# Attention and gated FFN on one core: a PSUM ring without skipped places, a new order of transfers at both ends, results taken from PSUM, and weight scales made on GpSimd

## The chip, the cores and the metric

The kernel runs on one core of one Trainium2 chip. The metric is the device time of an execution in microseconds (us), as the median of several runs; lower is better. The five engines of the core are called PE (TensorE, matmuls), DVE (VectorE), ACT (ScalarE), POOL (GpSimd) and SP (SyncE, which here only issues transfers). "DMA" is the core's 16 transfer engines.

## The reference

The program is an attention over 16 sequences, followed by a gated FFN whose weights are quantized to three values, and a residual.

```python
# x: (16, 256, 512) = (B, C, T); 16 heads of 16
Q, K, V = (proj(Wq), proj(Wk), proj(Wv))        # einsum('oc,bct->bto'), then split in heads
att = jnp.einsum('bhqd,bhkd->bhqk', Q, K) * (1.0 / math.sqrt(Dh)) + b[0]
att = att * m + (1.0 - m) * NEG_INF             # m: mask over the key positions
y = jnp.einsum('bhqk,bhkd->bhqd', softmax(att), V)      # back to (B, C, T)

def ternary_quant(w_fp32, g=64):
    w = w_fp32.astype(jnp.bfloat16)
    w_g = w.reshape(-1, g)
    scale = jnp.clip(jnp.mean(jnp.abs(w_g), axis=-1, keepdims=True), 1e-08, None)
    q = jnp.clip(jnp.round(w_g / scale), -1, 1)
    return w + jax.lax.stop_gradient((q * scale).reshape(w.shape) - w)

gate, up = jnp.split(jnp.einsum('bsd,hd->bsh', y, ternary_quant(w_gate_up)), 2, axis=-1)
h = jax.nn.silu(gate) * up                      # 2048 wide
return x + jnp.einsum('bsh,dh->bsd', rms_norm(h), ternary_quant(w_proj))
```

## The kernel before

**Attention.** It goes batch by batch (NB = 16). A batch has 32 **units**: four groups of four heads, eight units to a group. In a unit PE makes two *max* matmuls of 128x512 scores (`mx`, L842), of which DVE takes the row maximum (`neg_max`, L646), and two *score* matmuls of the group before the last one (`sc`, L815) with the maximum already subtracted by extra rows of the operand; ACT takes their Exp (`probs`, L543). Every second unit PE multiplies the probabilities by V (`av_ps`, L852). Since the scores lag the maxima by two groups, the last two groups' scores are made in a **drain** of 16 units after the last batch. A group's maxima have to come back as operand rows: PE turns them (L747), ACT copies (L536), POOL splits them into a leading part and a rest (`split_max`, L450 and L452), and SP loads them into rows of the operand tile `qk_even` or `qk_odd` (`load_max`, L340, four transfers). Some units carry a further job, called a **turn** (the table `TURNS`): the turning of maxima, the projections of the next batch's Q and K (units 3, 5, 13, 15; L732), the turning of the results `y` (units 19, 21, 25, 26; L751) and the projection of V (units 23, 27; L741).

**The ring.** All matmuls but those by V write into seven PSUM banks used in turn (`RING = 7`). Before a matmul writes, PE waits for whoever reads the bank's last use (`bank_free`). The places come from one table for all batches; so that a batch's uses end on a whole round, five places are skipped (`SKIP_AFTER = (3, 5, 13, 15, 23)`), and uses that do not happen in the first and last batch keep their places too. A skip means that the next uses find the bank of six uses back, not of seven.

**Weights.** In every batch three chunks of 128x512 of the FFN's weights are quantized: ACT casts them three times (`wb` bf16, `wsign`, `wmag`; L555, at the units of `CAST_AT`), DVE makes the group sums `wabs` (L662, `SUM_AT`), `wscale` (L667), `wlimit` (L671) and the comparison `wbig` (L675, `COMPARE_AT`), and POOL multiplies in four steps (`weights`, L462 to L468). SP stores the result to `wgu_d` and `wp_d`. After the third chunk POOL splits the next x (`split_x`, L431 and L433, into `xh` and `xl`), which the turn at unit 3 of the next batch reads. POOL also splits Q and K into `parts` (L443, L445); SP stores and reloads these.

**SP** is one queue in program order: an issue that waits holds all behind it. Its body per batch: `load_max` of the batch before, x, the stores of `parts` and the `load_max` of groups 0 and 1 in the order of `TURNS`, the reloads of Q and K, `load_max` of group 2, the next weights, y, and the quantized weights. In the last batch the FFN's weights are fetched by transposing transfers instead (`turn_gate`, `turn_up`, `turn_proj`).

**FFN.** It begins after a barrier of all engines (L127): 8 pairs of sequences, each 16 steps `f` of gate and up matmuls (L1154) and the projection of the step before (L1140, accumulated in four banks `out_ps`). POOL adds the squares of `h` (L986). At the end of a pair ACT copies the four banks to `raw` (L1020), PE sums the squares over partitions (L1126), DVE and POOL make the inverse root (L1086, L997), and DVE scales and adds the residual (L1094); one 1 MB transfer stores the pair (L948). For all but the last pair this lies under the next pair's matmuls.

Of the kernel before, what the change touches and what calls it, by code (L numbers as in the profile page):

```python
# [63 lines left out]
SKIP_AFTER = (3, 5, 13, 15, 23)  # L64


def ring_order():

    order, place = [], 0
    for unit in range(NG * UNITS):  # L70
        taken = [("mx", unit, 0), ("sc", unit, 1), ("sc", unit, 0), ("mx", unit, 1)]
        if unit in TURNS:
            taken.append(("turn", *TURNS[unit]))
        for what in taken:
            order.append((what, place % RING))
            place += 1
        place += unit in SKIP_AFTER
    assert place % RING == 0
    return order


ORDER = ring_order()
BANK = dict(ORDER)


def happens(batch, what):

    if not isinstance(batch, int):
        return True
# [9 lines left out]
def last_user(batch, what):  # L99

    at = [w for w, _ in ORDER].index(what)
    while True:
        at -= 1
        if at < 0:
            at, batch = len(ORDER) - 1, batch - 1
            if isinstance(batch, int) and batch < 0:
                return None
        if ORDER[at][1] == BANK[what] and happens(batch, ORDER[at][0]):
            return batch, ORDER[at][0]

# [15 lines left out]
def attention(nc, at, shared, x, mask, wq, wk, wv, b, w_gate_up, w_proj, parts_d, bias_d, y_d, wgu_d, wp_d):  # L126
    with ExitStack() as ctx:  # L127
# [103 lines left out]
        w_step = sem("w_step")  # L231
        w_quant = sem("w_quant")
# [16 lines left out]
        def bank_of(kind, i):  # L249

            return ring[BANK["turn", kind, i]]

        def bodies(body):

            for batch in range(NB):
                body(batch, batch // 2, batch % 2, batch == 0, batch == NB - 1)

# [3 lines left out]
        def _(sp):  # L261
# [27 lines left out]

            def store_parts(batch, par, i):  # L290

                tile = 4 * batch + i - 4
                wait(sp, qk_split, tile + 1, sp_passed)
                for part in range(2):
                    sp.dma_start(parts_d[par, i // 2, HP * (i % 2):HP * (i % 2) + HP, DH * part:DH * part + DH, :],
                                 parts[:, i % 2, part, :].bitcast(F32)).then_inc(parts_out[i % 2], 16)
# [70 lines left out]
            def body(batch, half, par, first, last):  # L367
# [7 lines left out]
                for _, (kind, i) in sorted(TURNS.items()):  # L375
                    if kind == "qk" and not last:
                        store_parts(batch + 1, 1 - par, i)
                    elif kind == "max" and i in (0, 1):
                        load_max(group + i, par, i)
# [848 lines left out]
```

## Time and profile before

| | |
|---|---|
| time before, median of 3 runs | 1641.45 us (1640.27 to 1642.19) |
| the profiled execution | 1645.24 us, of it 1643.1 us span (first to last instruction) and 2.1 us around it |
| share of the span busy | PE 96%, DVE 61%, ACT 58%, POOL 41% |
| mean granted clock of TensorE | 0.976 of full speed |

The span has four parts: a start up to about 62 us in which the first batch's tiles come, the attention up to 890.46 us, its drain, and the FFN from 924.70 us. PE's 96% is an average over them; where PE waits is seen only stretch by stretch.

### The profile page before, as it was taken

To read this page: it belongs to the slowest core of one execution; us is meant where nothing else is said; L and a number is where in the kernel's file an instruction comes from. 1 tells how busy PE (TensorE), PEld (TensorE's weight loads), DVE (VectorE), ACT (ScalarE), POOL (GpSimd) and SP (SyncE) were. 2 spreads that over 40 slices of the span, in tenths; PEclk is the share of its full clock that TensorE was granted. 3 is DMA by queue.
4 is the path that set the end of the run, shared out by engine and by line. 5 is a ranking of instruction groups with operands and counts; after the bars stand their busy time and mean duration, and the time that the engine had idled before them with its cause. 6 is when DMAs were issued, how large, how long until landed. Compare 5 with 4: busy or idle time off the path is not lost. (4 is left out here: it accounts for less than half of the span.)

```text
span 1643.1 us, 24698 instructions
## 1 busy us (share of the span) xinstructions
PE 1582.5 (96%) x8332; PEld 974.7 (59%) x8332; DVE 996.8 (61%) x1709; ACT 948.9 (58%) x1861; POOL 674.0 (41%) x696
## 2 busy tenths in 40 slices
PE   5899999999999999999998899999999999999997
PEld 3344444444444444444433588888888888888885
DVE  4788998889888988899887332323232323222232
ACT  2488778777878787877877543333343333333332
POOL 2454654565445545465425233423233332323221
PEclk7799999999999999999998899999999999999998
DMA  6556544564456445654548100201010010201010
GB/s 182 144 138 170 147 130 140 161 170 127 141 152 176 132 134 149 171 147 124 131 113 190 53 26 26 65 13 52 26 51 26 23 54 0 77 0 51 0 51 26
DMA packets 126824, 159.79 MB, mean 97 GB/s; under 512 B 39264, under 2 KB 64608, under 8 KB 126720
## 3 DMA queue, kind: packets, MB, share of 16 engines
q1 hardware_dynamic: 126720, 158.49, 34.6%
q8 instruction: 54, 0.88, 0.2%
q14 instruction: 50, 0.41, 0.1%
HBM read 94.14 MB, written 56.69 MB: 92 GB/s over the span
## 5 line engine op out<-in xcount | busy, mean ns | idle before, releaser
L646 DVE TENSOR_REDUCE neg_max<-ring 128x1 f32<-128x512 f32 x1024 | 648.2, 683 | 104.2 <-PE ring L842 103.8
L543 ACT ACTIVATE probs<-ring 128x512 f32<-128x512 f32 x1024 | 558.8, 594 | 182.7 <-PE ring L815 177.9
L986 POOL TENSOR_TENSOR ssq<-ssq,sq 128x512 f32<-128x512 f32 x120 | 167.9, 1399 | 447.3 <-ACT sq L1034 447.3
L1077 DVE TENSOR_TENSOR h<-up_ps,silu 128x512 f32<-128x512 f32 x128 | 88.5, 692 | 405.8 <-PE up_ps L1154 327.7
L852 PE MATMUL av_ps<-probs,vx 128*32 128x512 f32 x2048 | 278.4, 616 | 0.3 <-ACT probs L543 0.2
L1032 ACT ACTIVATE hh<-h 128x512 fp32r<-128x512 f32 x128 | 80.9, 632 | 250.3 <-DVE h L1077 250.3
L842 PE MATMUL ring<-qk_even 50*128 50x512 f32 x512 | 204.1, 478 | 16.6 <-DMA qk_even<-parts_d 9.6
L842 PE MATMUL ring<-qk_odd 50*128 50x512 f32 x512 | 202.7, 459 | 3.3 <-ACT probs L543 0.7
L1154 PE MATMUL gate_ps<-yh,wgu 128*128 128x512 f32 x512 | 199.8, 390 | 2.3 <-PEq L127 2.3
L1140 PE MATMUL out_ps<-wp,hh 128*128 128x512 f32 x512 | 200.1, 391 | 0.4 <-DVE hl L1081 0.4
L1154 PE MATMUL gate_ps<-yl,wgu 128*128 128x512 f32 x512 | 199.7, 390 | 0.0
L1154 PE MATMUL up_ps<-yh,wgu 128*128 128x512 f32 x512 | 199.6, 390 | 0.0
L1154 PE MATMUL up_ps<-yl,wgu 128*128 128x512 f32 x512 | 199.6, 390 | 0.0
L1140 PE MATMUL out_ps<-wp,hl 128*128 128x512 f32 x512 | 199.3, 389 | 0.0
L815 PE MATMUL ring<-qk_odd 52*128 52x512 f32 x512 | 181.1, 458 | 9.8 <-DMA qk_odd<-max_p 5.0
L815 PE MATMUL ring<-qk_even 52*128 52x512 f32 x512 | 184.6, 460 | 5.7 <-DMA qk_even<-max_p 3.8
L1026 ACT ACTIVATE silu<-gate_ps 128x512 f32<-128x512 f32 x128 | 76.7, 599 | 191.8 <-PE gate_ps L1154 191.8
L842 PEld LDWEIGHTS ring<-qk_even 50*128 50x128 f32 x512 | 85.7, 194 | 148.4 <-ACT probs L543 65.2
L842 PEld LDWEIGHTS ring<-qk_odd 50*128 50x128 f32 x512 | 85.5, 187 | 138.0 <-ACT probs L543 70.4
L1081 DVE TENSOR_TENSOR hl<-h,hh 128x512 fp32r<-128x512 f32 x128 | 88.6, 692 | 88.0 <-ACT hh L1032 88.0
L443 POOL CAST parts<-qk_f 128x512 fp32r<-128x512 f32 x60 | 36.6, 610 | 238.7 <-DVE qk_f L620 126.5
L1154 PEld LDWEIGHTS gate_ps<-yh,wgu 128*128 128x128 f32 x512 | 96.3, 188 | 22.6 <-issue 2.6
(93 smaller groups left out, 2209.7 us busy)
## 6 DMA issues: line engine op xcount, KB each, us to landing
parts_d<-parts SPq DMA_DIRECT2D x120, 256.0 KB
qk_even<-parts_d SPq DMA_DIRECT2D x128, 128.0 KB
qk_odd<-parts_d SPq DMA_DIRECT2D x128, 128.0 KB
xs<-in_x_dram SPq DMA_DIRECT2D x16, 512.0 KB, 3.8
wf<-in_L_ffn_w_gate_up_dram SPq DMA_DIRECT2D x32, 256.0 KB, 2.9
qk_even<-parts_d SPq DMA_DIRECT2D x128, 64.0 KB
qk_odd<-parts_d SPq DMA_DIRECT2D x128, 64.0 KB
y_d<-y_s SPq DMA_DIRECT2D x16, 512.0 KB, 4.0
```

The lines of the kernel that those rows point to most:

```text
L543: act.activation(probs[:, k, 2 * half + odd, :], bank[:, :], ACT.Exp).then_inc(exp_done, 1)
L646: dve.tensor_reduce(out=neg_max[:, par, c:c + 1], in_=bank[:, :], axis=AX.X, op=ALU.max, negate=True).then_inc(max_done, 1)
L815: pe.matmul(ring[BANK["sc", unit, odd]][:, :], qk[gpar][rows, 1, pair, P * k:P * k + P], qk[gpar][rows, 0, pair, :], start=True, stop=True ...
L842: pe.matmul(ring[BANK[what]][:, :], qk[par][rows, 0, pair, P * q:P * q + P], qk[par][rows, 1, pair, :], start=True, stop=True).then_inc(ma ...
L852: last = pe.matmul(av_ps[32 * h:32 * h + 32, :], vx[:, par, k, GH * g + h, :], probs[:, k, h, :], start=(k == 0), stop=(k == TT - 1), tile ...
L986: pool.tensor_tensor(ssq[:, par, :], ssq[:, par, :], sq[:, f % 2, :], ALU.add).then_inc(ssq_done, 1)
L1026: act.activation(silu[:, f % 2, :], gate_ps[f % 2][:, :], ACT.Silu).then_inc(silu_done, 1)
L1032: act.activation(hh[:, f % 2, :], h[:, f % 2, :], ACT.Copy).then_inc(hh_done, 1)
L1077: dve.tensor_tensor(h[:, f % 2, :], up_ps[f % 2][:, :], silu[:, f % 2, :], ALU.mult).then_inc(h_done, 1)
L1081: dve.tensor_tensor(hl[:, f % 2, :], h[:, f % 2, :], hh[:, f % 2, :], ALU.subtract).then_inc(hl_done, 1)
L1140: last = pe.matmul(out_ps[i][:, :], part[:, f % 2, P * i:P * i + P], wp[:, f, :], start=(f == 0 and part is hh), stop=(f == FT - 1 and par ...
L1154: last = pe.matmul(bank[f % 2][:, :], wgu[:, f, side, k, :], part[par][:, k, :], start=(k == 0 and part is yh), stop=(k == KT - 1 and part ...
```

## The change

1. **Ring.** `place_banks` walks through all batches and gives each use that happens the next of the seven places; there are no skips. `BANK` is now by batch.
2. **Weights.** ACT casts only `wb` and `wsign`. POOL makes `wmag` as `wb` times `wsign`, then `wscale` and `wlimit` (`scale_w`); DVE sums from `wb` with absolute values and no longer makes the two small tiles. The third comparison moves from unit 26 to unit 28.
3. **Start.** `load_max` of group 0 is issued ahead of x of batch 2, the first two stores of `parts` for batch 1 go out from ACT's queue (after units 6 and 8), and `load_shift(1)` moves behind `load_max` of group 1.
4. **Last batch and drain.** `turn_proj` of 448 columns goes ahead of `load_max` of group 60, only `turn_gate(0, 9)` stands ahead of that of group 62, and `load_max` of group 63 follows the weights' stores; the other transposing transfers follow it.
5. **End of the FFN.** The squares of the last step are added by DVE, the sum over partitions goes to another bank between the last projections, and the results are made from PSUM: three by DVE, one by ACT and POOL. Four stores of 256 KB take the place of one of 1 MB.

```diff
-SKIP_AFTER = (3, 5, 13, 15, 23)
...
+def place_banks():
+    holder, bank_of, before = [None] * RING, {}, {}
+    for batch in range(NB + 1):
+        for unit in range(NG * UNITS):
+            uses = [("mx", unit, 0), ("sc", unit, 1), ("sc", unit, 0), ("mx", unit, 1)]
+            if unit in TURNS:
+                uses.append(("turn", *TURNS[unit]))
+            for what in uses:
+                if not happens(batch, what):
+                    continue
+                place = len(bank_of) % RING
+                bank_of[batch, what], before[batch, what] = place, holder[place]
+                holder[place] = batch, what
+    return bank_of, before
...
-        CAST_AT = [3, 4, 10, 12, 13, 14, 18, 20, 21]
+        CAST_AT = [4, 10, 12, 13, 18, 20]
         SUM_AT = [12, 15, 24]
-        COMPARE_AT = [17, 22, 26]
+        COMPARE_AT = [17, 22, 28]
...
+            def scale_w(batch, c):
+                n = CHUNKS * batch + c
+                wait(pool, w_cast, 2 * n + 2, pool_passed)
+                pool.tensor_tensor(wmag[:, c, :], wb[:, c, :], wsign[:, c, :], ALU.mult).then_inc(w_mag, 1)
+                wait(pool, w_sum, n + 1, pool_passed)
+                pool.tensor_scalar(wscale[:, c, :], wabs[:, c, :], 1.0 / QUANT, MIN_SCALE, ALU.mult, ALU.max).then_inc(w_scale, 1)
+                wait(pool, w_scale, n + 1)
+                pool.tensor_scalar(wlimit[:, c, :], wscale[:, c, :], ROUND_UP, 1.0, ALU.mult, ALU.mult).then_inc(w_limit, 1)
...
-                wait(dve, w_cast, 3 * (CHUNKS * batch + c) + 3)
-                dve.tensor_reduce(out=wabs[:, c, :], in_=wmag[:, c, :].rearrange("p (g q) -> p g q", q=QUANT),
-                                  axis=AX.X, op=ALU.add).then_inc(w_sum, 1)
+                wait(dve, w_cast, 2 * (CHUNKS * batch + c) + 1)
+                dve.tensor_reduce(out=wabs[:, c, :], in_=wb[:, c, :].rearrange("p (g q) -> p g q", q=QUANT),
+                                  axis=AX.X, op=ALU.add, apply_absolute_value=True).then_inc(w_sum, 1)
...
             def compare_w(batch, c):
+                wait(dve, w_mag, CHUNKS * batch + c + 1)
                 wait(dve, w_limit, CHUNKS * batch + c + 1)
...
+                    if batch == 0 and unit - 3 in turns and turns[unit - 3] in (("qk", 0), ("qk", 1)):
+                        store_parts(act, 1, 1, turns[unit - 3][1])
...
-            inverse(PAIRS - 1)
-            for i in range(4):
-                finish(PAIRS - 1, i)
+            dve.wait_ge(sq_done, FT * PAIRS)
+            dve.wait_ge(ssq_done, FT * PAIRS - 1)
+            dve.tensor_tensor(ssq[:, 1, :], ssq[:, 1, :], sq[:, (FT - 1) % 2, :], ALU.add).then_inc(ssq_done, 1)
+            inverse(PAIRS - 1, gate_ps[0])
...
+            for i, used in ((1, 1), (2, 2), (0, 4)):
+                dve.wait_ge(last_used, used)
+                dve.scalar_tensor_tensor(out=res[:, i, :], in0=out_ps[i][:, :], scalar=inv[:, 1, i:i + 1], in1=xt[:, i, :],
+                                         op0=ALU.mult, op1=ALU.add).then_inc(last_done[i], 1)
...
-            project(PAIRS - 1, FT - 1)
-            sum_squares(PAIRS - 1, 1)
+            pe.wait_ge(hl_done, FT * PAIRS)
+            for i in (1, 2, 3, 0):
+                if i == 3:
+                    sum_squares(PAIRS - 1, 1, gate_ps[0])
+                for part in (hh, hl):
+                    last = pe.matmul(out_ps[i][:, :], part[:, (FT - 1) % 2, P * i:P * i + P], wp[:, FT - 1, :],
+                                     start=False, stop=part is hl)
+                last.then_inc(last_used, 1)
```

The order of the instructions shows three places. The first is POOL at the end of a batch: the third chunk of the weights (`wq_81` and `wq_82` are the two scratch tiles of the products) and the split of x behind it. Before:

```order
L450 CAST max_p<-max_f 16x128
L452 TENSOR_TENSOR max_p<-max_f,max_p 16x128
L462 TENSOR_TENSOR wq_81<-wbig,wsign 128x512
L464 TENSOR_TENSOR wq_82<-wq_81,wscale 128x512
L466 TENSOR_TENSOR wq_81<-wq_82,wb 128x512
L468 TENSOR_TENSOR wq_82<-wb,wq_81 128x512
L431 CAST xh<-xs 128x512
L433 TENSOR_TENSOR xl<-xs,xh 128x512
```

Now the same place, with the line numbers of the changed kernel:

```order
L440 CAST max_p<-max_f 16x128
L442 TENSOR_TENSOR max_p<-max_f,max_p 16x128
L447 TENSOR_TENSOR wmag<-wb,wsign 128x512
L449 TENSOR_SCALAR wscale<-wabs 128x8
L451 TENSOR_SCALAR wlimit<-wscale 128x8
L461 TENSOR_TENSOR wq_81<-wbig,wsign 128x512
L463 TENSOR_TENSOR wq_82<-wq_81,wscale 128x512
L465 TENSOR_TENSOR wq_81<-wq_82,wb 128x512
L467 TENSOR_TENSOR wq_82<-wb,wq_81 128x512
L421 CAST xh<-xs 128x512
L423 TENSOR_TENSOR xl<-xs,xh 128x512
```

Three operations have come in ahead of the chunk's products, and the split of x still stands behind them. The second place is DVE in the same part of the batch, from the sum of the third chunk to the comparison. Before:

```order
L662 TENSOR_REDUCE wabs<-wmag 128x8
L646 TENSOR_REDUCE neg_max<-ring 128x1
L667 TENSOR_SCALAR wscale<-wabs 128x8
L646 TENSOR_REDUCE neg_max<-ring 128x1
L671 TENSOR_SCALAR wlimit<-wscale 128x8
L655 RECIPROCAL rsum<-ring 128x16
L657 TENSOR_TENSOR y_s<-ring,rsum 128x256
L646 TENSOR_REDUCE neg_max<-ring 128x1 x2
L675 TENSOR_TENSOR wbig<-wmag,wlimit 128x512
```

Now:

```order
L666 TENSOR_REDUCE wabs<-wb 128x8
L650 TENSOR_REDUCE neg_max<-ring 128x1 x2
L659 RECIPROCAL rsum<-ring 128x16
L661 TENSOR_TENSOR y_s<-ring,rsum 128x256
L650 TENSOR_REDUCE neg_max<-ring 128x1 x2
L659 RECIPROCAL rsum<-ring 128x16
L661 TENSOR_TENSOR y_s<-ring,rsum 128x256
L650 TENSOR_REDUCE neg_max<-ring 128x1 x4
L672 TENSOR_TENSOR wbig<-wmag,wlimit 128x512
```

The two small operations are gone, and the comparison stands four reductions and one result tile later. The third place is SP in the last batch, from the `load_max` of group 59 (the first row) to the last transfer of the attention. Before:

```order
L340 DMA qk_even<-max_p 1x8x128 x4
L340 DMA qk_odd<-max_p 1x8x128 x8
L875 DMA yf<-y_d 128x4x256 x2
L327 DMA_TRANSPOSE gu_n<-wgu_d 128x4x1152
L330 DMA_TRANSPOSE gu_n<-wgu_d 128x4x1152
L340 DMA qk_odd<-max_p 1x8x128 x4
L327 DMA_TRANSPOSE gu_n<-wgu_d 128x4x896
L330 DMA_TRANSPOSE gu_n<-wgu_d 128x4x640
L333 DMA_TRANSPOSE p_n<-wp_d 128x16x480
L406 DMA y_d<-y_s 128x4x256
L409 DMA wgu_d<-wq_82 128x512 x2
L410 DMA wp_d<-wq_82 128x512
```

Now:

```order
L324 DMA qk_even<-max_p 1x8x128 x4
L317 DMA_TRANSPOSE p_n<-wp_d 128x16x448
L324 DMA qk_odd<-max_p 1x8x128 x8
L868 DMA yf<-y_d 128x4x256 x2
L311 DMA_TRANSPOSE gu_n<-wgu_d 128x4x1152
L324 DMA qk_odd<-max_p 1x8x128 x4
L392 DMA y_d<-y_s 128x4x256
L314 DMA_TRANSPOSE gu_n<-wgu_d 128x4x1152
L397 DMA wgu_d<-wq_82 128x512 x2
L398 DMA wp_d<-wq_82 128x512
L324 DMA qk_odd<-max_p 1x8x128 x4
L311 DMA_TRANSPOSE gu_n<-wgu_d 128x4x896
```

Behind the last rows of before come the `load_max` of group 63 and two small transposing transfers; now that `load_max` has three large transposing transfers fewer ahead of it in the queue between group 62 and itself, and the transfer of 448 rows stands ahead of groups 60 and 61.

## Rows read from the trace of the kernel before

**Rows 1.** Windows: stretch, length, busy us (count) PE PEld DVE ACT POOL; clock, DMA, GB/s.

```profile
29.19:62.32 33.13, 24.71 (x59) 12.29 (x60) 22.93 (x40) 4.06 (x8) 7.30 (x10) 0.60 0.70 165
...
301.56:355.00 53.44, 52.86 (x327) 23.46 (x324) 48.02 (x87) 42.48 (x88) 28.05 (x33) 1.00 0.56 154
...
835.93:890.46 54.53, 50.14 (x276) 18.49 (x274) 46.92 (x84) 40.69 (x81) 16.78 (x20) 0.91 0.47 116
...
890.46:919.68 29.22, 21.76 (x117) 5.48 (x113) 7.80 (x15) 18.41 (x37) 12.20 (x15) 0.77 0.59 140
...
1628.14:1643.10 14.96, 3.94 (x16) 3.20 (x16) 2.90 (x5) 2.06 (x4) 2.12 (x2) 0.64 0.19 71
```

**Rows 2.** Timeline: start, us, engine, line, operation [idle before]; two steady units.

```profile
303.69 0.73 PE L815 MATMUL ring<-qk_even 52*128 52x512 f32 x2
...
304.23 2.48 DVE L646 TENSOR_REDUCE neg_max<-ring 128x1 f32<-128x512 f32 x4 [0.22 <-PE ring L842]
```

**Rows 3.** Timeline, unit 15 of that batch.

```profile
325.77 0.68 DVE L620 SCALAR_TENSOR_TENSOR qk_f<-ring,mask_b 128x512 f32<-128x512 f32 x1
...
326.30 0.50 PE L842 MATMUL ring<-qk_odd 50*128 50x512 f32 x1
...
326.51 0.52 PE L815 MATMUL ring<-qk_even 52*128 52x512 f32 x2
```

**Rows 4.** Timeline, units 25 to 27 of that batch, DVE, POOL and PE.

```profile
344.66 1.16 POOL L468 TENSOR_TENSOR wq<-wb,wq 128x512 bf16<-128x512 bf16 x1
...
344.92 0.93 DVE L667 TENSOR_SCALAR wscale<-wabs 128x8 bf16<-128x8 f32 x1
...
346.36 0.24 DVE L671 TENSOR_SCALAR wlimit<-wscale 128x8 f32<-128x8 bf16 x1
...
347.29 1.08 PE L815 MATMUL ring<-qk_odd 52*128 52x512 f32 x2
```

**Rows 5.** Timeline, from the third comparison to the turn of the next unit 3.

```profile
348.33 0.68 DVE L675 TENSOR_TENSOR wbig<-wmag,wlimit 128x512 bf16<-128x512 bf16 x1
...
349.09 1.16 POOL L462 TENSOR_TENSOR wq<-wbig,wsign 128x512 bf16<-128x512 bf16 x1 [2.52 <-DVE wbig L675]
...
349.56 2.47 DVE L646 TENSOR_REDUCE neg_max<-ring 128x1 f32<-128x512 f32 x4
...
356.40 1.28 POOL L433 TENSOR_TENSOR xl<-xs,xh 128x512 fp32r<-128x512 f32 x1
...
360.49 0.50 PE L732 MATMUL ring<-xh,w_h 128*128 128x512 f32 x1
```

**Rows 6.** Timeline of the start, POOL, SP's queue (SPq) and PE.

```profile
47.65 0.45 POOL L452 TENSOR_TENSOR max_p<-max_f,max_p 16x128 fp32r<-16x128 f32 x1
...
55.34 4.75 SPq L340 DMA_DIRECT2D qk_even<-max_p  x4
...
62.32 0.79 PE L815 MATMUL ring<-qk_even 52*128 52x512 f32 x2 [3.82 <-DMA qk_even<-max_p]
```

**Rows 7.** Timeline of the last batch, SP's queue.

```profile
843.66 2.65 SPq L340 DMA_DIRECT2D qk_even<-max_p  x4
```

**Rows 8.** Timeline of the drain.

```profile
892.76 7.43 SPq L333 DMA_TRANSPOSE p_n<-wp_d  x1
...
906.77 0.79 PE L815 MATMUL ring<-qk_odd 52*128 52x512 f32 x2 [5.01 <-DMA qk_odd<-max_p]
...
924.70 0.47 PE L1154 MATMUL gate_ps<-yh,wgu 128*128 128x512 f32 x1 [2.34 <-PEq L127]
```

**Rows 9.** Timeline of the end of the FFN.

```profile
1632.50 1.84 PE L1126 MATMUL out_ps<-ones,ssq 128*128 128x1 f32 x8 [2.25 <-ACT raw L1020]
...
1634.61 1.02 POOL L997 TENSOR_TENSOR inv<-inv,power 128x4 f32<-128x4 f32 x1 [5.37 <-DVE inv L1086]
...
1635.66 2.74 DVE L1094 SCALAR_TENSOR_TENSOR res<-raw,inv,xt 128x512 f32<-128x512 f32 x4 [1.13 <-POOL inv L997]
...
1638.43 0.39 SPq L948 DMA_DIRECT2D out_dram<-res  x1
```

More of the change, by code:

```diff
@@ L96, in happens @@
     return 1 <= batch <= NB - 1 if what[1] == "y" else 0 <= batch < NB - 1
[L99 to L109, printed above, removed]
+def place_banks():
[12 more added lines that the diff above has]
+    return bank_of, before
+BANK, BEFORE = place_banks()
 Shared = namedtuple("Shared", "wgu wp gu_n p_n yf yh yl gate_in up_in proj_in gate_cast up_cast y_in y_lead y_split y_out")
@@ L256, in bodies, with store_parts @@
                 body(batch, batch // 2, batch % 2, batch == 0, batch == NB - 1)
+        def store_parts(queue, batch, par, i):
+            wait(queue, qk_split, 4 * batch + i - 3)
+            for part in range(2):
+                queue.dma_start(parts_d[par, i // 2, HP * (i % 2):HP * (i % 2) + HP, DH * part:DH * part + DH, :],
+                                parts[:, i % 2, part, :].bitcast(F32)).then_inc(parts_out[i % 2], 16)
         block = ctx.enter_context(nc.Block())
@@ L288, in _ @@
             load_w(0)
[L290 to L296, printed above, removed]
             def store_first(i, n):
@@ L370, in body @@
                     load_max(group - 1, 1 - par, NG - 1)
-                if not isinstance(batch, int) or batch + 2 < NB:
+                if last:
+                    sp.wait_ge(w_out, 16 * CHUNKS * (batch - 1))
+                    sp.wait_ge(v_ready, 2 * NB)
+                    sp.wait_ge(k_copied, 2 * NB)
+                    turn_proj(0, D - 4 * NB)
+                if first:
+                    load_max(0, 0, 0)
+                if batch + 2 < NB:
                     wait(sp, v_ready, 2 * batch + 2, sp_passed)
@@ L375, in body @@
                 for _, (kind, i) in sorted(TURNS.items()):
-                    if kind == "qk" and not last:
-                        store_parts(batch + 1, 1 - par, i)
-                    elif kind == "max" and i in (0, 1):
+                    if kind == "qk" and not last and (i >= 2 or not first):
+                        store_parts(sp, batch + 1, 1 - par, i)
+                    elif kind == "max" and (i == 1 or i == 0 and not first):
                         load_max(group + i, par, i)
+                if first:
+                    load_shift(1)
                 if not last:
@@ L823, in step @@
                     bank_free(batch, ("turn", kind, i))
-                    bank = bank_of(kind, i)
+                    bank = bank_of(batch, kind, i)
                     if kind == "max":
@@ L841, in max_bank @@
                 bank_free(batch, what)
-                pe.matmul(ring[BANK[what]][:, :], qk[par][rows, 0, pair, P * q:P * q + P],
+                pe.matmul(ring[BANK[batch, what]][:, :], qk[par][rows, 0, pair, P * q:P * q + P],
                           qk[par][rows, 1, pair, :], start=True, stop=True).then_inc(max_scored, 1)
@@ L973, in add_squares @@
                 at_f = 9 if first else 5
-                for f in range(FT):
+                for f in range(FT if more else FT - 1):
                     if first and f + EARLY < FT:
```

113 lines of the change are left out of this document (52 added, 61 removed).

## The prediction

> **What bounds the kernel now.** I read the busy times by stretch first, because a share over the whole span says nothing of a kernel with four stages. In the FFN PE never waits until its last step, and the change leaves its loop alone; so only four places count, and [rows 1] give one line to each: the start (33.13 us, of which PE works 24.71 at a clock of 0.60), one steady batch (53.44 us, PE 52.86, DVE 48.02), the last batch (54.53 us at a clock of 0.91) with the drain behind it (29.22 us, ACT 18.41, PE 21.76 at 0.77), and the end (14.96 us, with no engine over 3.94). Then I read the timeline in each for what PE waits for.
>
> In plain units of a steady batch PE and DVE hold each other: four reductions take 2.48 us and DVE then waits 0.22 for PE [rows 2], so two units take 2.70 us, 32 units at least 43. A bank comes back after seven uses there, before and after the change, and that cycle stays. What a batch takes above it are the turns and a few waits.
>
> **The change part by part.** The sum is made against the profiled execution, 1645.24 us. That is 3.8 us above the median of 1641.45, so 3.8 goes off at the end.
>
> *Ring, steady batches.* The skip after unit 13 sets the score matmuls of unit 15 behind the copy of K: the copy ends at 326.45 and they start at 326.51, 0.21 us after the max matmul ahead of them at 326.30 [rows 3]. Unit 17 shows the same. In the new table one of the two score matmuls takes a free bank, and the one that waits for the copy comes second. I count 0.4 us a batch for both units; nothing if the second one waits as long.
>
> *Weights, steady batches.* `wscale` takes 0.93 us while POOL multiplies, and `wlimit` 0.24 [rows 4]. DVE is late by these; the two score matmuls of unit 27 take 1.08 us where they take 0.73 in a plain unit [rows 2, 4]. Those 0.35 go, with a little at the next unit: 0.5 us. In the other chunks nothing waits for DVE, so nothing is gained there. The cast that ACT loses saves nothing: ACT is busy 42.48 of 53.44. POOL gets three operations more per chunk: one product like L468, 1.16 us, and two small ones. No row shows a small one on POOL; the bounds are 0.24, what DVE took for one [rows 4], and 1.02, the smallest arithmetic step of POOL in the trace [rows 9]. I take 0.35, since they move hardly any data. Three chunks are some 5.6 us on 28.05 busy of 53.44: it fits, and of the third chunk's only the products, not these, stand behind the comparison.
>
> What does not fit is the third comparison's new place. Before, it starts at 348.33, POOL starts the products at 349.09, ends the split of x at 356.40 + 1.28 = 357.68, and PE takes that x at 360.49 [rows 5]: a slack of 2.8 us. Two units later DVE starts it after the four reductions that end at 352.03; without its own 0.6 us ahead of them, and 0.4 less for the waits that went, at about 351.0, 2.7 us later. The split then ends at 360.4 and PE can start at 360.5. But PE would now be there 0.5 earlier than before, at 360.0. So a new wait of about 0.5 us comes at unit 3 of every batch, with the projection and the rest of PE's queue behind it, DVE and ACT next. Of the 0.9 us gained about 0.4 stays. I take 0.25, because POOL's eight operations of this chain stand partly beside DVE's work. Fourteen batches: **-3.5 us**, from -13 (0.9 each, if the chain is 0.5 us shorter) to +8 (if it is 1 us longer).
>
> *Start.* The first group's maxima are split at 48.10, but `load_max` is issued from 55.34 to 60.09, behind the shift rows, x and a store of `parts`; PE gets going at 62.32 after 3.82 us of waiting [rows 6]. Now it stands ahead of them. Issued at 48.1, with 2.65 [rows 7] to 4.75 us of issue and the 2.23 from its end to PE's start, it lets PE go on at 53.0 to 55.1. PE's own work in the stretch is 24.71 us, from 29.19 to 53.9 [rows 1]. I take 54.3: **-8 us**, from -5.5 (the stores on ACT's queue or x become late, and SP has little room after that) to -9.3.
>
> *Last batch.* Here uses that do not happen keep no places any more, so nearly every matmul finds a bank of seven uses back instead of three to six. DVE is busy 46.92 of 54.53 [rows 1]; less `wscale` and `wlimit` three times it is 45.1. PE's 276 instructions would take 276/327 of 52.86, or 44.6 us, at the clock of a steady batch. Both floors are 45; I take 47: **-7.5 us**. It is bounded by -9.4 and by -4: `load_max` of group 59 is issued until 846.31, 10.4 us into the batch [rows 7], and a faster batch comes to unit 8, which needs it, at about 11; and a `turn_proj` of the kind that held SP for 7.43 us [rows 8] now stands ahead of groups 60 and 61.
>
> *Drain.* `load_max` of group 63 waits behind the same 7.43 us of `turn_proj` and goes out only at 902.95; PE waits 5.01 us for it [rows 8]. Now only one large transposing transfer and the weights' stores are near it. The 5.0 go, and with them part of the low clock: PE's matmuls run at 0.77 [rows 1]. The drain cannot be shorter than ACT's 18.41. I take **-7 us**, from -4 to -10.8. The transfers that now follow group 63 (three transposing ones of the kind shown and two small ones, about 9 us of issue) lie under the rest of the drain, which was still 17.9 us from PE's first matmul after the wait to the FFN's first.
>
> *End.* Before, PE's last work is the sum over partitions, 1.84 us at 1632.50, then the inverse on POOL (1.02), four results (2.74) and the store at 1638.43 [rows 9], 4.67 us before the end of the span. Now the sum stands between the projections, which begin at 1628.14: two of them (0.9 us), the sum (1.0 to 1.8) and the inverse (1.2 with its waits) are done at 1631.3 to 1632.1; three results at 0.69 each follow, to 1634.2. ACT's copy and POOL's addition for the fourth lie beside them. The store of a quarter of the bytes lands 3 to 4 us later: 1637.2 to 1638.2. **-5.5 us**, from -4.5 to -6.5.
>
> The sum is -8 - 3.5 - 7.5 - 7 - 5.5 = -31.5: 1613.7 for the profiled execution, **1610 us** against the median.
>
> **The rivals.** *B: the split of x is in time.* If the comparison starts half a microsecond earlier than I reckon, all 0.9 us a batch stay: 9 us more, 1601. For it speaks that all I put against it is 0.5 us; against it, that the chain's durations are all in [rows 5].
>
> *C: the transfers take back what the order gives.* At the start and in the last batch SP has no slack by [rows 6, 7], so PE waits for groups 59 or 60, and after waits its clock is lower: the last batch, at 0.91, took 50.14 us of PE time for the 44.6 us of work above [rows 1]. Half of that, 2.8 us, is my price for one fall. With the lower bounds at the start (-5.5), in the last batch (-4) and in the drain (-5), about 1619 to 1622.
>
> *P: DVE and POOL block each other.* `wscale` started at 344.92 and ended with POOL's product of 344.66 to 345.82: 0.93 us for what `wlimit`, also 128x8, does in 0.24 [rows 4]. POOL's products of the first chunk now begin later, behind three more operations, and can reach the second comparison. If DVE stands there for one product, 1.16 us, in every batch, 16 us are lost: about 1626. The Trainium skill ("SBUF — State Buffer", on the two separate sides) says that DVE with two SBUF inputs and a reading GpSimd share one port pair, held for a whole instruction, whichever starts first; by that rule the loss is real where the two meet, and the 0.93 agrees with it in size.
>
> *D, the other side: the new wait at unit 3 lowers the clock.* If PE's wait for the split of x makes the clock fall as the waits of the last batch did, each batch pays my 2.8 us: 14 x 2.8 = 39 against a gain of 31.5, so 1610 + 39, near 1649 and slower. It decides from 31.5/14 = 2.25 us a batch on. Against it: in the steady batch PE waits as long for ACT and DVE many times and has a clock of 1.00 [rows 1].
>
> **How the numbers follow.** Two executions cannot be told apart within 0.2%, 3.3 us. My forecast (1603 to 1617): 0.47. B: 0.20. C: 0.21. P: 0.05. D: 0.05. Unforeseen small: 0.02. All but D and that are faster by over 0.2%: faster 0.93, same 0.02, slower 0.05. The range goes from below B, by the bounds of start and drain, to above C and near P: 1595 to 1624.
>
> **What would show it.** Right: PE's first score matmul at 53 to 55 us; a batch of 53.0 to 53.4 us with PE waiting 0.3 to 0.8 us for `xl` at unit 3; no `wscale` on DVE; a last batch of 46 to 49 us; no wait for `max_p` in the drain and 26 to 29 us from it to the FFN; 9 to 10 us from the last projection to the end. Wrong: a batch under 52.8 us (B); PE waiting for `max_p` in batch 0 or the last one (C); a comparison longer than 1 us (P); a clock under 0.98 in a steady batch (D), or a batch longer than 53.5.

## The result, and the profile after

The changed kernel takes 1613.78 us (median of 4 runs, 1611.87 to 1619.63) against 1641.72 of before in the same comparison: a ratio of 0.9837, 95% interval 0.9811 to 0.9864. The forecast was 1610, the range 1595 to 1624. The profiled execution took 1612.86 us with a span of 1611.1: 32.4 us less than the profiled execution of before, where the sum said 31.5. Between the medians the gain is 27.9 us: the profiled execution of before lies 3.5 above its median, that of the changed kernel 0.9 below.

The stretches of the changed kernel, cut at the same events as [rows 1], with the FFN's loop added: length; busy time and count of PE, PEld, DVE, ACT and POOL; clock; DMA share; GB/s. The fourth line is drain and barrier together, from unit 0 of the drain to the FFN's first matmul.

```profile
28.42:52.69 24.27, 19.75 (x59) 11.15 (x59) 22.48 (x37) 3.55 (x7) 8.22 (x12) 0.71 0.74 195
292.72:346.13 53.41, 52.40 (x327) 23.32 (x324) 46.95 (x81) 41.12 (x85) 32.69 (x42) 1.00 0.53 152
827.06:874.81 47.75, 44.63 (x278) 17.43 (x275) 45.01 (x78) 38.73 (x78) 21.28 (x29) 1.00 0.63 148
874.81:899.04 24.23, 18.48 (x134) 6.09 (x130) 19.43 (x25) 18.40 (x38) 13.36 (x19) 1.00 0.67 150
899.04:1602.49 703.45, 703.03 (x3121) 582.47 (x3121) 209.40 (x299) 262.11 (x457) 218.72 (x169) 1.00 0.10 34
1602.49:1611.10 8.61, 3.01 (x16) 2.31 (x16) 2.77 (x5) 0.69 (x1) 2.28 (x2) 0.87 0.33 122
```

Read beside [rows 1]: the steady batch is as long as it was, 53.41 against 53.44. The whole gain stands in the start, the last batch, the drain and the end. PE's first score matmul stands at 52.69 instead of 62.32 (-9.6, of which 0.8 is lost again up to the last batch), the last batch is 6.8 us shorter, drain and barrier took 34.24 us (890.46 to 924.70) and take 24.23 (-10.0), the FFN's loop is unchanged, the end is 6.35 us shorter. Together -32.0.

Why the steady batch stayed shows at unit 3. The timeline of the changed kernel there, from the third comparison of one batch to the projection in the next, as [rows 5]:

```profile
341.60 1.29 DVE L650 TENSOR_REDUCE neg_max<-ring 128x1 f32<-128x512 f32 x2 [0.79 <-PE ring L835]
342.80 0.68 DVE L672 TENSOR_TENSOR wbig<-wmag,wlimit 128x512 bf16<-128x512 bf16 x1
343.57 1.15 POOL L461 TENSOR_TENSOR wq<-wbig,wsign 128x512 bf16<-128x512 bf16 x1 [3.75 <-DVE wbig L672]
344.14 0.49 PE L835 MATMUL ring<-qk_odd 50*128 50x512 f32 x1 [0.22 <-DVE neg_max L650]
348.26 0.61 POOL L421 CAST xh<-xs 128x512 fp32r<-128x512 f32 x1
350.87 1.28 POOL L423 TENSOR_TENSOR xl<-xs,xh 128x512 fp32r<-128x512 f32 x1
352.29 0.47 PE L725 MATMUL ring<-xh,w_h 128*128 128x512 f32 x1 [0.60 <-ACT probs L545]
```

The split of x ends at 350.87 + 1.28 = 352.15 and PE starts at 352.29 after 0.60 us of waiting. The row puts the wait down to an Exp that ends within 0.05 us of POOL's step, so the row alone does not decide between them. Runs below do: with one more product on POOL the wait grows and is put down to POOL's step, and it is gone where the split of x comes earlier. The predicted wait is there. In between, at 344.14, PE waits 0.22 us for the reduction behind the comparison; that is all that the comparison costs there on DVE. The first row is one to remember for later: before unit 28 DVE waits 0.79 us, because PE has just spent 1.7 us on the projection of V.

The gain that was forecast for the weights is there too. The two score matmuls of unit 27, which took 1.08 us before [rows 4], take 0.73:

```profile
338.79 0.73 PE L808 MATMUL ring<-qk_odd 52*128 52x512 f32 x2
```

Followed unit by unit, by the start of the max matmuls in the middle batches of both traces, PE gains 0.26 us up to unit 27, 0.36 in unit 27 and 0.13 in unit 28, loses 0.14 in unit 30 behind the third comparison and 0.64 at unit 3. The balance is nothing.

The start, as [rows 6]: `load_max` of group 0 now goes out as soon as SP is through with the sides, and PE waits 2.35 us instead of 3.82.

```profile
47.39 2.78 SPq L324 DMA_DIRECT2D qk_even<-max_p  x4
52.69 0.80 PE L808 MATMUL ring<-qk_even 52*128 52x512 f32 x2 [2.35 <-DMA qk_even<-max_p]
```

The last batch and the drain, as [rows 7, 8]. The first two rows are SP's issue for group 59 and PE's wait for it at unit 8; the last four are the transfers around group 63, PE's wait for that, 0.47 us instead of 5.01, and the FFN's first matmul.

```profile
835.38 2.66 SPq L324 DMA_DIRECT2D qk_even<-max_p  x4
839.49 0.50 PE L808 MATMUL ring<-qk_even 52*128 52x512 f32 x2 [1.24 <-DMA qk_even<-max_p]
...
871.61 5.70 SPq L314 DMA_TRANSPOSE gu_n<-wgu_d  x1
879.29 2.66 SPq L324 DMA_DIRECT2D qk_odd<-max_p  x4
883.32 0.50 PE L808 MATMUL ring<-qk_odd 52*128 52x512 f32 x2 [0.47 <-DMA qk_odd<-max_p]
899.04 0.76 PE L1168 MATMUL gate_ps<-yh,wgu 128*128 128x512 f32 x1 [2.33 <-PEq L111]
```

The end, as [rows 9]: the sum over partitions (L1140) takes 0.95 us between the projections instead of 1.84 behind them (its granted clock is 1.00, that of before 0.50, the lower of the two levels), three results come straight from PSUM in 2.07 us, and the last of the four stores is issued by 1606.58 + 2.11 = 1608.69, 2.4 us before the end of the span.

```profile
1603.52 0.95 PE L1140 MATMUL gate_ps<-ones,ssq 128*128 128x1 f32 x8
1604.74 1.02 POOL L995 TENSOR_TENSOR inv<-inv,power 128x4 f32<-128x4 f32 x1 [6.60 <-DVE inv L1091]
1605.80 2.07 DVE L1129 SCALAR_TENSOR_TENSOR res<-out_ps,inv,xt 128x512 f32<-128x512 f32 x3 [1.13 <-POOL inv L995]
1606.56 1.27 POOL L1012 TENSOR_TENSOR res<-raw,xt 128x512 f32<-128x512 f32 x1 [0.80 <-ACT raw L1072]
1606.58 2.11 SPq L961 DMA_DIRECT2D out_dram<-res  x4
```

### The profile page after: what moved, and what is told of

It is laid out like the page before. It is cut to its first block and busy times, and to the rows that moved or that the text cites. A ratio compares the mean times of both kernels' runs of the same rounds, so it can differ in the third digit from the quotient of the medians.

```text
span 1611.1 us, 24700 instructions
## 1 busy us (share of the span) xinstructions
PE 1559.1 (97%) x8332; PEld 969.0 (60%) x8332; DVE 987.9 (61%) x1613; ACT 925.7 (57%) x1810; POOL 747.5 (46%) x840
## 5 line engine op out<-in xcount | busy, mean ns | idle before, releaser
L845 PE MATMUL av_ps<-probs,vx 128*32 128x512 f32 x2048 | 273.6, 606 | 2.1 <-ACT probs L545 2.1
L835 PE MATMUL ring<-qk_even 50*128 50x512 f32 x512 | 195.9, 469 | 14.6 <-DMA qk_even<-parts_d 10.8
L835 PE MATMUL ring<-qk_odd 50*128 50x512 f32 x512 | 196.8, 453 | 4.7 <-DVE neg_max L650 2.8
L1168 PEld LDWEIGHTS gate_ps<-yl,wgu 128*128 128x128 f32 x512 | 96.7, 189 | 20.1
```

What stands on the lines that cost most here:

```text
L835: pe.matmul(ring[BANK[batch, what]][:, :], qk[par][rows, 0, pair, P * q:P * q + P], qk[par][rows, 1, pair, :], start=True, stop=True).then ...
L845: last = pe.matmul(av_ps[32 * h:32 * h + 32, :], vx[:, par, k, GH * g + h, :], probs[:, k, h, :], start=(k == 0), stop=(k == TT - 1), tile ...
L1168: last = pe.matmul(bank[f % 2][:, :], wgu[:, f, side, k, :], part[par][:, k, :], start=(k == 0 and part is yh), stop=(k == KT - 1 and part ...
```

## The experiments

Eleven kernels ran. The first seven ask what sets a steady batch, the others take the order of the transfers and the end apart. A batch's period is read between the turns of maxima at unit 1 of two batches in a row; where most batches agree, one stands for all.

**The split of x ahead of the third chunk's products.**

```diff
             split_x(0)
+            split_x(1)
...
-                if not last:
-                    split_x(batch + 1)
...
                 scale_w(batch, 2)
+                if batch + 2 < NB:
+                    split_x(batch + 2)
                 weights(batch, 2)
```

> The changed kernel with POOL's split of the next x moved ahead of the third chunk's four products (it then waits only for the projection of V at unit 27). Theory 1, the chain from the third comparison over the products to the split of x sets the batch: the 0.6 us wait at unit 3 goes, the period falls from 53.42 to about 52.75 us, 14 batches give 9 us, so about 1604.5. Theory 2, the period is set by the cycle of PE, DVE and the ring and the wait at unit 3 only moves to another unit: period 53.3 to 53.5, time 1612 to 1614. Theory 3: the products end 4 us later, the weights' stores hold load_max in SP's queue and PE waits at unit 8: period over 53.5, time 1615 to 1625.

1612.41 us, ratio 0.9828 (0.9805 to 0.985): not to be told from the changed kernel. The wait at unit 3 is gone, the period is 53.13 us. So 0.28 us a batch is back, not 0.66, and in the median even that is lost in the spread. None of the three theories has it. The timeline at units 28 and 29 shows what took the rest:

```profile
341.22 1.28 POOL L423 TENSOR_TENSOR xl<-xs,xh 128x512 fp32r<-128x512 f32 x1
342.05 1.00 DVE L673 TENSOR_TENSOR wbig<-wmag,wlimit 128x512 bf16<-128x512 bf16 x1
342.45 1.08 POOL L421 CAST xh<-xs 128x512 fp32r<-128x512 f32 x1
343.71 0.50 PE L836 MATMUL ring<-qk_odd 50*128 50x512 f32 x1 [0.54 <-DVE neg_max L651]
```

The comparison takes 1.00 us where it takes 0.68 alone, POOL's cast behind it 1.08 instead of 0.61, and PE waits 0.54 us for the reduction behind the comparison where it waited 0.22 in the changed kernel: 0.32 more, which is what the comparison lost. The split of x, moved up, runs into it. This is rival P, in an experiment and not in the change: there the 48 comparisons have a median of 0.683 us and at most 0.878, here a median of 0.869. The rule of the Trainium skill ("SBUF — State Buffer", the two separate sides) that DVE with two SBUF inputs and a reading GpSimd exclude each other for a whole instruction agrees with these rows in the main: the comparison starts 0.45 us before POOL's step ends and loses 0.32, and POOL's cast starts 0.60 us before the comparison ends and loses 0.47.

**One more product in POOL's chain.**

```diff
                 wait(pool, w_step, 3 * n + 3)
+                if c == 2:
+                    wait(pool, w_more, batch)
+                    pool.tensor_tensor(more[:, :], wb[:, c, :], wsign[:, c, :], ALU.mult).then_inc(w_more, 1)
```

> The changed kernel with one more product of 128x512 on POOL (1.16 us, into a tile that nobody reads) ahead of the third chunk's last product. Theory 1: each of 14 batches gets 1.2 us longer, 54.6 us, PE waits 1.8 us at unit 3, time 1613.8 + 17 = 1631. Theory 2: POOL's chain has slack, period 53.4, time within 2 us of 1614. Rival D of the prediction, that a longer wait makes the clock fall: a period over 55.5, a clock under 0.98 in a steady batch, time over 1645.

1633.93 us, ratio 0.9949 (0.9934 to 0.9965). Two batches by their windows, and PE's wait at unit 3 behind the second:

```profile
137.37:193.44 56.07, 53.90 (x328) 23.84 (x324) 46.95 (x81) 41.17 (x85) 33.82 (x43) 0.97 0.51 138
...
300.69:355.23 54.54, 52.32 (x327) 23.34 (x325) 46.96 (x81) 41.07 (x85) 33.84 (x43) 1.00 0.55 148
```

```profile
358.28 1.26 POOL L425 TENSOR_TENSOR xl<-xs,xh 128x512 fp32r<-128x512 f32 x1
359.69 0.47 PE L730 MATMUL ring<-xh,w_h 128*128 128x512 f32 x1 [1.70 <-POOL xl L425]
```

Of 1.16 us added, 1.13 arrives in the period: POOL's chain sets the batch of the changed kernel, and has no slack. In this trace PE waits 1.68 to 1.70 us at unit 3 thirteen times. After eleven of these waits the clock stays at 1.00. After two it falls for a moment, and each of these two batches (the first row is one) has a mean clock of 0.97 and takes 56.07 us, 1.5 more. So rival D falls as it was priced, 2.8 us in every batch; the fall that it names does come after such a wait, but seldom.

**The third comparison at unit 26, as before.**

```diff
-        COMPARE_AT = [17, 22, 28]
+        COMPARE_AT = [17, 22, 26]
```

> The changed kernel with the third comparison back at unit 26. Theory 1: the chain starts 2.1 us earlier, no wait for x at unit 3; the comparison's 0.6 us on DVE come back to units 26 and 27 and cost 0.1 to 0.5 us there, so a period of 52.8 to 53.2 us and 1605 to 1610. Theory 2, the cycle of PE, DVE and the ring sets the batch: period 53.4 and 1613. Theory 4, the comparison costs DVE's whole 0.6 us at unit 26 and what was gained there is gone: period 53.4 too, but with PE waiting for neg_max at unit 27 and not for x at unit 3.

1617.52 us, ratio 0.984 (0.9816 to 0.9864), not to be told from the changed kernel; a period of 53.23. Theory 1 had 52.8 to 53.2 and 1605 to 1610, so it missed the time. The last batch of this profile took 52.0 us for 46.95, at a clock of 0.90, which hides what the period gave. There is no wait at unit 3, but DVE now waits 1.00 us for POOL's limit, with its reductions queued behind, and PE, which gains 0.36 us in unit 27 here too, loses 0.44 in unit 28. That is near theory 4, though what costs is the wait for the limit and not the comparison's own length:

```profile
339.93 0.20 POOL L451 TENSOR_SCALAR wlimit<-wscale 128x8 f32<-128x8 bf16 x1
340.23 0.69 DVE L672 TENSOR_TENSOR wbig<-wmag,wlimit 128x512 bf16<-128x512 bf16 x1 [1.00 <-POOL wlimit L451]
341.47 2.48 DVE L650 TENSOR_REDUCE neg_max<-ring 128x1 f32<-128x512 f32 x4
```

**The new ring alone, on the kernel before.** `place_banks` and nothing else.

> The kernel before with the new placing of banks alone (no skips, only uses that happen). Theory 1: the ring gives 0.4 to 0.5 us a steady batch, kept here since the split of x has its 2.8 us of slack: period 52.9 to 53.0, 14 batches 6 to 7 us; the last batch 6 to 7 us shorter, the drain up to 1: about 1641.5 - 13.5 = 1628. Theory 2, the ring gives nothing in a steady batch: period 53.4, and only the last batch gains: about 1635.

1635.96 us, ratio 0.9959 (0.9944 to 0.9973). Windows: a batch, the last batch from its turn at unit 1 to that of the drain, the rest of the drain with the barrier.

```profile
303.22:356.38 53.16, 52.56 (x326) 23.58 (x324) 48.04 (x87) 42.46 (x88) 28.02 (x32) 1.00 0.55 151
835.00:882.34 47.34, 44.58 (x274) 17.38 (x273) 45.19 (x84) 39.71 (x81) 16.86 (x20) 1.00 0.50 124
882.34:914.27 31.93, 18.53 (x119) 5.94 (x118) 8.57 (x22) 16.92 (x36) 12.34 (x17) 0.84 0.53 125
```

```profile
897.20 0.79 PE L800 MATMUL ring<-qk_odd 52*128 52x512 f32 x2 [8.82 <-DMA qk_odd<-max_p]
```

The ring is worth 0.26 us a steady batch, between the two theories, and 6.4 us in the last: nearly all of the gain there. Before, cut the same way, the last batch was this:

```profile
838.73:892.46 53.73, 49.41 (x275) 18.21 (x273) 46.14 (x84) 40.29 (x81) 16.78 (x20) 0.90 0.46 114
```

Of the 6.4 us PE's busy time makes 4.8 (49.41 to 44.58), so the larger part is the clock, 0.90 before and 1.00 here. The ring does not secure it: the last batch of the run with the comparison at unit 26 has this ring, a wait of 2.00 us for DVE, and a clock of 0.90. The medians differ by 6.8 us, the two profiled executions by 10.3. The wait for group 63 grew from 5.0 to 8.8 us. SP's queue takes nearly as long as ever (18.65 us from the load of group 62 to that of group 63, 19.75 before), and PE only comes to it sooner.

The ring also changes the start. Before, PE waits 4.6 us in all for DVE between the max matmuls of the first batch, and is through with the work ahead of its first score matmul only at 58.49:

```profile
58.00 0.49 PE L842 MATMUL ring<-qk_even 50*128 50x512 f32 x1
```

With the ring alone these waits are gone and that work ends at 50.41, but the old order of the transfers then makes PE wait:

```profile
49.91 0.50 PE L827 MATMUL ring<-qk_even 50*128 50x512 f32 x1
62.06 0.79 PE L800 MATMUL ring<-qk_even 52*128 52x512 f32 x2 [11.65 <-DMA qk_even<-max_p]
```

**Without the change's part on the weights.** ACT casts three times, DVE makes scale and limit, the third comparison stands at unit 26; the rest is as changed.

```diff
-        CAST_AT = [4, 10, 12, 13, 18, 20]
+        CAST_AT = [3, 4, 10, 12, 13, 14, 18, 20, 21]
...
-                scale_w(batch, 2)
...
+                    if unit - 1 in SUM_AT:
+                        scale_w(batch, SUM_AT.index(unit - 1))
```

> The changed kernel without its part on the weights: ACT casts three times, DVE makes scale and limit, the third comparison at unit 26. The ring alone had 53.18 us a batch. Theory 1: that part gave nothing in a steady batch and its late comparison cost 0.24, so undoing it gives 53.18 and a time 3.4 us lower, 1610; the last batch 0.4 us longer. Rival: DVE's relief by 1.8 us a batch is worth something with the other parts in place: period 53.4 or more, 1614 or more.

1611.01 us, ratio 0.98 (0.9782 to 0.9819), period 53.19:

```profile
349.23:402.42 53.19, 52.62 (x326) 23.54 (x325) 48.03 (x87) 42.49 (x88) 28.01 (x32) 1.00 0.52 150
```

As expected, the part on the weights as a whole cost some 0.25 us a batch. With 1.1 us less DVE work (46.95 against 48.03) and 1.4 us less of ACT's it gains 0.49 in units 27 and 28, and its late comparison costs 0.14 in unit 30 and 0.64 at unit 3, which takes what the ring had gained as well. The time alone would not settle it, since 2.8 us is within the spread; the period does, as it repeats to 0.05 us.

**The third comparison at unit 27.** The first row of the changed kernel's chain above suggested this place.

```diff
-        COMPARE_AT = [17, 22, 28]
+        COMPARE_AT = [17, 22, 27]
```

> The changed kernel with the third comparison at unit 27, where PE makes the projection of V for 1.7 us and DVE then waits 0.8 us for a max matmul. Theory 5, an operation of DVE is free in a unit with a long turn and costs PE 0.4 to 0.5 us in a plain one, because DVE has 0.22 us to spare there: the comparison costs nothing at unit 27, and its chain to the split of x ends 1.3 to 1.9 us earlier than at unit 28, so no wait at unit 3 either: period 52.6 to 52.8 us, time about 1604. Rival: DVE's sum over the batch decides, not the place: period 53.1 to 53.25 as in the two runs at units 26 and 28, time 1610 to 1612.

1603.99 us, ratio 0.9753 (0.9736 to 0.977). One number moved by one unit is worth 10 us. DVE at that place, with the next reductions, and POOL and PE at unit 3:

```profile
337.42 1.28 DVE L650 TENSOR_REDUCE neg_max<-ring 128x1 f32<-128x512 f32 x2
338.62 0.68 DVE L672 TENSOR_TENSOR wbig<-wmag,wlimit 128x512 bf16<-128x512 bf16 x1
341.16 2.48 DVE L650 TENSOR_REDUCE neg_max<-ring 128x1 f32<-128x512 f32 x4 [0.38 <-PE ring L835]
...
346.69 1.28 POOL L423 TENSOR_TENSOR xl<-xs,xh 128x512 fp32r<-128x512 f32 x1
349.41 0.50 PE L725 MATMUL ring<-xh,w_h 128*128 128x512 f32 x1
```

```profile
352.09:404.77 52.68, 52.29 (x328) 23.36 (x324) 47.03 (x81) 41.07 (x86) 32.74 (x41) 1.00 0.54 155
```

The comparison has its 0.68 us, runs while PE projects V, and DVE waits for PE right behind it; the split of x ends at 347.97, 1.4 us before PE wants it. DVE's sum over the batch is that of the changed kernel (47.03 and 46.95), so the sum does not decide. Against the run without the weights' part (53.19) the period is 0.5 us shorter: what that part was forecast to give is left once the comparison stands where nothing holds it. Most of the 0.73 against the changed kernel is the chain's wait of 0.60, as theory 1 had it; that the place is free on DVE too is worth about 0.1, since the comparison at unit 28 made PE wait only 0.22.

**Two more operations in units of turns.**

```diff
-        SUM_AT = [12, 15, 24]
-        COMPARE_AT = [17, 22, 27]
+        SUM_AT = [5, 15, 24]
+        COMPARE_AT = [13, 22, 27]
```

> The run with the comparison at unit 27, and besides the first sum at unit 5 (was 12) and the first comparison at unit 13 (was 17), units in which PE projects Q or K and DVE waits for it. Theory 5: two more operations of 0.6 us leave places where PE waits for them; each gives back 0.2 to 0.5 us a batch: period 52.0 to 52.5 us, time 1595 to 1600. Rival, the sum decides: same as the run with the comparison at unit 27 alone.

1603.78 us, ratio 0.9752 (0.9738 to 0.9766): the time of the run before it. The period is 52.50, at the edge of what was expected: 0.18 less for two operations, where theory 5 had 0.2 to 0.5 for each. So an operation of DVE is cheaper in such a unit, but not by its length. It is about what PE loses of the ring's gain in units 21 to 23 in the run before, and here does not. In the profiled execution the gain of these batches went in the last one:

```profile
350.00:402.50 52.50, 51.78 (x326) 22.76 (x324) 47.11 (x80) 41.06 (x84) 32.23 (x41) 1.00 0.53 150
...
818.50:867.77 49.27, 46.47 (x274) 17.95 (x273) 44.39 (x78) 38.82 (x78) 21.65 (x29) 0.93 0.58 142
```

There PE waited 1.33 us for group 59 at unit 8 and the clock of the batch is 0.93. Other executions with nearly the same wait (1.24 and 1.28 us) kept 1.00, so it is not the wait's length alone.

**`load_max` of the last group ahead of the stores of y and the weights**, on top of the two changes before it.

```diff
-                if not first:
-                    load_max(group - 1, 1 - par, NG - 1)
...
                     load_qkx(batch + 1, 1 - par, 3)
+                    load_max(group + 3, par, NG - 1)
```

> The run with the sums and comparisons in the units of turns, and besides SP's load_max of a batch's last group goes ahead of the stores of y and of the weights (some 2.5 us of issue), in every batch but the last. Theory 6, SP's order makes PE wait at unit 8, in the last batch always (1.3 us, after which the clock can fall for the rest of it, 2 us more) and in single others (1 us): no wait for max_p at unit 8 in any batch, the last batch 45.5 to 46.5 us at a clock of 1.00, time 1599 to 1601.5. Rival: the maxima themselves come late, or the stores held up by it stall POOL; then the wait stays or a new one comes, 1603 or more.

1599.31 us (5 runs, 1598.72 to 1601.59), ratio 0.9732 (0.9719 to 0.9745): the lowest median of all, though its interval just touches that of the run before. No batch waits for `max_p` at unit 8 any more; in the last one a wait of 0.69 us at unit 16 is left, for group 60 behind the transposing transfer of 448 rows.

```profile
819.23:865.44 46.21, 43.84 (x274) 16.78 (x272) 44.36 (x78) 38.28 (x78) 21.60 (x29) 1.00 0.66 153
```

**The drain's and the last batch's order as before**, in the changed kernel.

```diff
-                    turn_proj(0, D - 4 * NB)
...
+                    turn_up(0, EARLY)
                 load_max(group + 2, par, 2)
...
+                if last:
+                    turn_gate(EARLY, FT)
+                    turn_up(EARLY, FT - 2)
+                    turn_proj(0, D - 4 * NB)
...
-                if last:
-                    turn_up(0, EARLY)
...
             load_max(4 * NB - 1, 1, NG - 1)
-            turn_gate(EARLY, FT)
-            turn_up(EARLY, FT - 2)
```

> The changed kernel with SP's order of the last batch and the drain as before (the transposing transfers ahead of load_max of group 63 again). If that order made the drain: PE waits 8 to 9 us for max_p of group 63, more than the 5.0 us of before, since SP's queue takes as long as it did while the batch is 7 us shorter; the drain is 31 to 32 us instead of 22.2, the time 9 to 10 us higher, about 1623. If the ring made it: a drain of 22 to 25 us.

1625.27 us in one run. PE waits still longer than expected, 11.94 us, and drain and barrier take 35.6 us from the turn at unit 1 where the changed kernel takes 22.2:

```profile
895.48 0.79 PE L805 MATMUL ring<-qk_odd 52*128 52x512 f32 x2 [11.94 <-DMA qk_odd<-max_p]
```

So the order makes the drain's gain, and with the new ring it is worth more than the old wait shows.

**The start's order as before**, in the changed kernel.

```diff
+            load_shift(1)
...
-                if first:
-                    load_max(0, 0, 0)
...
-                if first:
-                    load_shift(1)
...
-                    if batch == 0 and unit - 3 in turns and turns[unit - 3] in (("qk", 0), ("qk", 1)):
-                        store_parts(act, 1, 1, turns[unit - 3][1])
```

> The changed kernel with the start's order as before (load_max of group 0 behind the shift rows, x and a store of parts; all stores from SP). If the order alone made the start's gain: PE waits over 9 us for max_p and makes its first score matmul at 62 us instead of 52.7; the two short waits at units 24 and of the next group go, so the fourth turn of maxima comes at 90.5 instead of 81.4, and the time is 9 us higher, about 1622. If the ring or ACT's fewer casts gave part of it: 57 to 61 us.

1622.43 us in one run, as expected: the first score matmul at 62.33, the fourth turn of maxima at 90.56. Without the new order nothing of the start's gain is left. The order alone would not make it either: with the old ring PE was busy until 58.49 (above), so by that trace at most 3.8 of the 9.6 us could have come. The new order on the old ring was not run.

```profile
62.33 0.80 PE L803 MATMUL ring<-qk_even 52*128 52x512 f32 x2 [12.39 <-DMA qk_even<-max_p]
```

**One store of 1 MB at the end.**

```diff
             for i in (1, 2, 3, 0):
                 sp.wait_ge(last_done[i], 1)
-                sp.dma_start(out.rearrange("(n a) (k p) d -> n p (a k) d", a=2, p=P)[PAIRS - 1, :, i, :], res[:, i, :]).then_inc(res_out, 16)
+            sp.dma_start(out.rearrange("(n a) (k p) d -> n p (a k) d", a=2, p=P)[PAIRS - 1], res[:, :, :]).then_inc(res_out, 16)
```

> The changed kernel with one store of 1 MB after the last result, instead of four of 256 KB. If the small stores make the end short: 4.7 us from the issue to the end of the span as before, against 3.2 us from the last result now, so the end is 1.4 us longer, 10.0 us from the last projection. If the results straight from PSUM and the early sum are all of it: 8.6 us as with four stores.

1616.87 us in one run; the comparison is made in the trace. The store is issued at 1610.36 and the span ends at 1615.1: 9.2 us after the sum over partitions began (1605.90), where the changed kernel needs 7.6 (1603.52 to 1611.10). The four stores are worth 1.6 us of the end's 6.35, and the earlier sum and the results from PSUM, which no run takes apart, the other 4.7.

```profile
1605.90 0.95 PE L1140 MATMUL gate_ps<-ones,ssq 128*128 128x1 f32 x8
1610.36 0.39 SPq L961 DMA_DIRECT2D out_dram<-res  x1
```

## Why the prediction held, and which steps missed

The time and the direction held, and in each of the five places what the change was to do there shows in the trace. But the term of the steady batches came to nothing, the start's rested on a floor that was not one, and three terms were too small. That these made up for the one that failed, to within 0.5 us between the profiled executions, is luck. Of the signs named for being right, the last batch and the wait at unit 3 came as said, the period lies at the upper edge (53.41), the start (52.69), the drain (24.23) and the end (8.61) fell below their ranges, and in the drain PE still waits 0.47 us for `max_p`.

- *Steady batches, -3.5: measured 0.* The step that names the new wait was right in mechanism and nearly in size: 0.60 us at unit 3 for 0.5, with the split of x last, and the run with one product more shows that this chain sets the batch. What failed is the term set against it, 0.9 us a batch, of which 0.75 came. The weights' 0.5 is there (0.36 in unit 27, 0.13 in unit 28). The ring's 0.4 is 0.26: in its own run PE is 0.45 us ahead at the turn of unit 17, and 0.27 at unit 27. And what the comparison itself costs on DVE at unit 28, 0.14, was put at nothing. With 0.75 gained and 0.64 and 0.14 lost nothing remains.
- *Start, -8: measured -9.6, of which -8.9 is left at the last batch.* The step that failed is the floor: I took PE's 24.71 us of work as given. It was work at a clock of 0.60, held up besides by 4.6 us of waits for DVE. With the new ring those waits are gone, and the work took 19.75 us at a clock of 0.71; the ring's part in the start was put at nothing. The two short waits that follow (0.57 and 0.92 us) are the lack of room on SP that was named.
- *Last batch, -7.5: measured -6.8*, of which the ring alone gives 6.4, the larger part of that by the clock (0.90 to 1.00). The wait for group 59 came where it was expected, 1.24 us.
- *Drain, -7: measured -10.0.* The term was mis-sized because the wait of before was taken as the price. With a batch 7 us shorter and SP's queue nearly as long as it was, the wait would have been 8.8 (ring alone) to 11.9 us (old order in the changed kernel). And the clock of the stage, 0.77 before, is 1.00.
- *End, -5.5: measured -6.35.* The sum took 0.95 us, below the 1.0 to 1.8 that I allowed; the 1.84 of before was the same work at half the clock. The results were ready 5.4 us after the projections began, where the forecast reckoned 6.1 with the longest sum alone. The span ended 3.2 us after the last result, as allowed (3 to 4).

Of the rivals, B is the world of the comparison at unit 27: with the split of x in time a batch is 0.75 us shorter than before, near B's 0.9, but the changed kernel is not in it. C's waits came, 0.57 us in batch 0, 0.92 in batch 1 and 1.24 for group 59 in the last, and cost little; its fall of the clock after a wait for group 59 was seen in the last batch of two runs (0.93 with the sums and comparisons in units of turns, 0.96 with one store). P did not happen in the change. For it the prediction set the 0.93 us of `wscale` beside a rule on two SBUF inputs; `wscale` reads only one tile, `wabs`, so that number says nothing of two inputs, and the comparison's 1.00 us above does. D did not come in the change, where every batch behind a wait of 0.60 us has a clock of 1.00; after 1.70 us it came in two batches of thirteen, at 1.5 us each.

## What to carry to other kernels

Price a moved instruction on both sides, for what it waits for and for what waits for it. The same 0.68 us comparison waited 1.00 us for its input at unit 26, made the chain behind it 0.60 us late at unit 28, and ran into another engine's step when that chain was moved instead; one unit between them was free on all sides and worth 10 us. A wait read in a trace is the price of an order only as long as the rest keeps its speed: when the stage ahead of a queue gets shorter and the queue does not, the wait grows, here from 5.0 us to 8.8 and 11.9. The same holds the other way round at the start, where by the traces the new order had room for its 9.6 us because the ring had shortened PE's own work.

## What the runs showed of the hardware

- The two small operations of POOL (128x8) take 0.25 and 0.20 us in the median, where DVE took 0.16 for each; the estimate was 0.35.
- DVE's comparison and POOL's split of x hold each other up when they overlap: 1.00 us for 0.68 of the comparison, and 1.08 for 0.61 of the cast behind it.
- The clock was 0.93 in one last batch with a wait of 1.33 us and 0.96 in another with 1.32, but 1.00 in two with 1.24 and 1.28. In one run the same wait of 1.70 us left it at 1.00 in eleven batches and was followed by 0.97 in two. The wait's length does not decide it here. What does stays open.
